# A graph network kernel on one core: slots of the first layer packed across blocks, and gathers awaited in groups

**Trace summary.** How to read it: one execution, slowest core, us unless ns; L and a number is a source line. 1 busy time by engine, 2 the same in 40 slices (tenths; PEclk the granted TensorE clock), 3 DMA queues, 4 the chain that set the end, 5 groups by cost and what they waited for, 6 DMA issues and landing times. The chain is left out here.

```text
span 9871.3 us, 222692 instructions
## 1 busy us (share of the span) xinstructions
PE 6693.5 (68%) x64938; PEld 5429.0 (55%) x64939; DVE 7560.3 (77%) x21630; ACT 5670.9 (57%) x12253; POOL 6532.5 (66%) x5762
## 2 busy tenths in 40 slices
PE   3893896466665666655666658878878867567775
PEld 2892895355454455544555545555555543266665
DVE  9779776577777677776777789989989980288886
ACT  4224226466665566665666659979979960044443
POOL 0777762177776777767777748858858861277776
PEclk8555556678887788887888889999999998788887
DMA  0110115532322323232222322212212226332323
GB/s 18 56 52 8 57 53 183 186 52 53 52 53 45 51 53 52 52 48 49 53 52 52 52 52 58 57 43 60 60 42 59 57 80 234 120 53 54 54 54 51
DMA packets 423323, 633.77 MB, mean 64 GB/s; under 512 B 275624, under 2 KB 332418, under 8 KB 399514
## 3 DMA queue, kind: packets, MB, share of 16 engines
q0 software_dynamic: 192912, 386.73, 18.8%
q1 hardware_dynamic: 162912, 160.51, 5.2%
q10 hardware_dynamic: 67401, 85.32, 2.5%
HBM read 529.07 MB, written 104.66 MB: 64 GB/s over the span
## 5 line engine op out<-in xcount | busy, mean ns | idle before, releaser
L898 POOL DMA_INDIRECT l_land<-table,l_words x3744 | 3589.1, 959 | 1167.5 <-issue 1155.6
L1796 POOL DMA_INDIRECT ell<-gat_stage_pay,gat_stage_at x816 | 1658.5, 2033 | 261.9 <-issue 248.4
L1475 PE MATMUL left_product_ps<-k_w,messageT 128*128 128x128 f32 x5616 | 1040.0, 342 | 530.1 <-ACT messageT L1510 529.4
L1475 PEld LDWEIGHTS left_product_ps<-k_w,messageT 128*128 128x128 f32 x5616 | 877.2, 238 | 735.4 <-ACT messageT L1510 734.4
L1469 PE MATMUL left_turned_ps<-ident,message 128*128 128x128 f32 x2808 | 559.4, 334 | 752.6 <-DVE message L1601 752.5
L1891 ACT COPY gat_probT<-gat_ps 128x512 f32<-128x512 f32 (+1 forms) x2100 | 1017.5, 552 | 76.7 <-PE gat_ps L1836 64.8
L244 POOL DMA_INDIRECT ell<-pay,position x816 | 842.5, 1032 | 289.9 <-issue 280.5
L2347 PE MATMUL rel_ps<-relation_parts,hot 128*128 128x128 bf16 x11328 | 790.0, 241 | 335.0 <-DVE hot L2448 334.0
L2347 PEld LDWEIGHTS rel_ps<-relation_parts,hot 128*128 128x128 bf16 x11328 | 767.9, 110 | 357.2 <-DVE hot L2448 356.1
L1526 ACT ACTIVATE weighed<-kept,l_prob 128x128 f32 x2784 | 889.3, 391 | 59.1 <-ACT l_prob L964 58.8
L1469 PEld LDWEIGHTS left_turned_ps<-ident,message 128*128 128x128 f32 x2808 | 387.2, 173 | 852.1 <-DVE message L1601 849.2
(11 more groups left out here) (350 smaller groups left out, 15433.1 us busy)
## 6 DMA issues: line engine op xcount, KB each, us to landing
gcn_edges<-counts SPq DMA_DIRECT2D x50, 1600.0 KB, 7.8
l_land<-table,l_words POOLq DMA_INDIRECT x3744
rows<-low_dram SPq DMA_DIRECT2D x34, 1536.0 KB
counts<-pair_turned_sb ACTq DMA_DIRECT2D x12, 3200.0 KB
logs<-pair_logs ACTq DMA_DIRECT2D x12, 3200.0 KB, 18.2
ell<-pay,position POOLq DMA_INDIRECT x816
ell<-gat_stage_pay,gat_stage_at POOLq DMA_INDIRECT x816
l_words<-ell SPq DMA_DIRECT2D x476, 8.0 KB
```

The costliest lines, as they stand in the source:

```text
L898: pool.indirect_dma_start(self.land[:, p, s, :], None, table[:, :], bass.IndirectOffsetOnAxis(ap=self.words[:, p, s, 0:1], axis=0)).then_i ...
L1475: mm = pe.matmul(right_ps[:, k * H + j, :], messageT[:, k, j, :], k_w[:, :], start=True, stop=True)
L1796: pool.indirect_dma_start(c.ells[1][:, :], bass.IndirectOffsetOnAxis(ap=stage_at[n % 2][:, t:t + 1], axis=0), stage_pay[n % 2][:, t, :], N ...
```

**Old kernel.**

| what | value |
|---|---|
| median of three runs | 9868.61 us |
| profiled execution: its own time, its span | 9873.25 us, 9871.3 us |
| busy over the span | DVE 77%, PE 68%, POOL 66%, ACT 57% |
| stretch with the weighing of the first layer (`weighed`) | from the slice 1974 to 2221 us to the slice 5675 to 5922 us |
| reductions of `weighed` in a slice of 247 us there | 24 to 25, fewer (17 to 22) where hops begin and end |
| stretch 3500 to 4100 us: GpSimd's wait before gathers | 144.4 us over 474 gathers, all "issue" |
| same stretch: VectorE's wait for ScalarE's weighing | 28.1 us |
| same stretch: TensorE's granted clock by slice | 0.81 to 0.82 |

**Task.**

```python
def _L0_gnn_ref(entity_emb, edge_emb, q_w, k_w, edge_index, edge_type, _):
    head, tail = edge_index; rel = edge_emb[edge_type]; agg = entity_emb
    for _ in range(3):                                   # hops
        h, t = agg[head], agg[tail]
        att = jnp.sum((h @ q_w) * jnp.tanh(rel * t @ k_w), axis=1)
        w = softmax of att over the edges of one head    # max, exp, sum, divide
        summed = segment_sum(w[:, None] * rel * t, head)
        agg = summed / max(count, 1); agg = agg / max(norm(agg), 1e-12)
        out = out + agg + entity_emb
# third layer: h = gcn_conv(h, src, dst, W1, b1); h = gcn_conv(h, src, dst, W2, b2); then two dense layers
# gcn_conv (second): agg = segment_sum((feat * norm_src @ W)[src], dst); relu(agg * norm_dst + b)
```

**Patch.**

1. First layer: a block's first slot follows directly on the last of the block before, so that one body may hold the last slots of one block and the first of the next. Each block visits every body that it touches; slots of the other block are masked. The number of bodies is that of all slots by eight; the number of softmax visits is the number of bodies plus 24.
2. The class `Running` (kept in the kernel before for another layer) replaces `Softmax` in the first layer: the maximum is taken by the fused instruction that masks the scores, one ScalarE instruction gives all exponentials, and the rescaling of `total` is fused with its addition.
3. The loops of VectorE and ScalarE go by blocks with the first visit ahead of the loop, and `right` is released once per body.
4. The plan words and the pair counts take the offset of a block within its first body into account.
5. Second convolution: the result is written to HBM in seven parts as they are made, and TensorE waits for the 25 gathers in groups of five.

```diff
-                step(V.tensor_scalar(nb_i[:, :], degree_ps[:, :], 1.0, float(H - 1), ALU.max, ALU.add))
 ...
+                else:
+                    step(V.tensor_scalar(nb_f[:, :], degree_ps[:, :], 1.0, None, ALU.max))
 ...
+                    step(V.tensor_scalar(c.plans[0][:, 2 * NB:2 * NB + 1], end_f[:, NB - 1:NB], 1.0, None, ALU.add))
+                    step(V.scalar_tensor_tensor(out=end_f[:, :], in0=end_f[:, :], scalar=1.0, in1=base_f[:, :],
+                                                op0=ALU.add, op1=ALU.subtract))
 ...
-        soft = Softmax(nc, ctx, top, "l0", 1)
+        soft = Running(nc, ctx, top, "l0")
 ...  ScalarE
+                    with act.Fori(0, NB) as b:
+                        many, first = stream.visits(act, b)
+                        seen = act.snap(hop * (all_bodies + (NB - 1)) + first + b)
 ...
+                        visit(n0, seen)
+                        with act.Fori(1, many) as i:
+                            for k in range(HALVES):
+                                tanh(n0 + i, k)
+                            move_kinds(m0 + i + 2)
+                            move_messages(n0 + i + 1, 0)
+                            act.wait_ge(weighed_ready[0], seen + i)
+                            keep(n0 + i + 1, 0)
+                            soft.exponentials(act, seen + i)
+                            act.wait_ge(soft.prob_ready, seen + i + 1)
+                            weigh(n0 + i, 0)
+                            move_messages(n0 + i + 1, 1)
+                            weigh(n0 + i, 1)
+                            act.wait_ge(weighed_ready[1], seen + i)
+                            keep(n0 + i + 1, 1)
 ...  VectorE
+                def block_of(hop, b, first_of_all):
 ...
+                    if not first_of_all:
+                        collect(seen)
+                        v.drain()
+                        soft.extend(total[:, :], part[:, :])
+                        finish_block((b + (-1)).with_bounds(min_val=0, max_val=NB - 1))
+                    soft.begin(lefts[:, bass.ds(b, 1)])
+                    V.memset(total[:, :], 0.0)
+                    v.drain()
+                    soft.mark(c.iota_row)
+                    score(n0)
+                    V.tensor_tensor(soft.absent[:, 0:S], soft.absent[:, 0:S],
+                                    ahead[:, bass.ds(b, 1), :].rearrange("p a s -> p (a s)"), ALU.max)
+                    v.drain()
+                    soft.scores()
+                    with v.Fori(1, many) as i:
 ...
+                        v.sem_inc(right_free, 1)
+                        kinds(body, w0 + i + 2, m0 + i + 2)
+                        messages(body + 1, n + 1, m0 + i + 1, 0)
+                        v.drain()
+                        soft.mark(c.iota_row)
+                        collect(seen + i)
+                        score(n)
+                        soft.extend(total[:, :], part[:, :])
+                        soft.scores()
+                        messages(body + 1, n + 1, m0 + i + 1, 1)
 ...  second convolution
-                pool.wait_ge(second_out, 16)
-                gather_rows(pool, z, c.perms[0], c.table_h, work, second_in)
+                pool.wait_ge(second_out, 16 * BANKS)
+                for b in range(NB):
+                    pool.indirect_dma_start(work[:, b, :], None, c.table_h[:, :],
+                                            bass.IndirectOffsetOnAxis(ap=c.perms[0][:, b, 0:1], axis=0)
+                                            ).then_inc(second_in[b // GROUP_OF], 16)
 ...
+                        if part and j % GROUP_OF == 0:
+                            pe.wait_ge(second_in[j // GROUP_OF], 16 * min(GROUP_OF, NB - j))
 ...
-                act.wait_ge(second_kept, BANKS)
-                act.dma_start(c.table_h[0:z.rows, :].rearrange("(b p) d -> p b d", p=P),
-                              res[:, :, :]).then_inc(second_out, 16)
+                for t in range(BANKS):
+                    act.wait_ge(second_kept, t + 1)
+                    act.dma_start(c.table_h[columns_of(t), :].rearrange("(b p) d -> p b d", p=P),
+                                  res[:, 4 * t:min(4 * t + 4, NB), :]).then_inc(second_out, 16)
```

More of the change, by code:

```diff
@@ L13 @@
 HALF_BITS = 15
+SLOT_BITS = 3
 BLANKS = 16
@@ L476, in _ @@
                 v.wait_ge(most_ready, q + 1)
-                step(V.tensor_scalar(nb_i[:, :], degree_ps[:, :], 1.0, float(H - 1), ALU.max, ALU.add))
[L478 to L485, removed]
+                if q:
+                    step(V.tensor_scalar(nb_i[:, :], degree_ps[:, :], 1.0, float(H - 1), ALU.max, ALU.add))
+                    step(V.tensor_scalar(halves_i[:, :], nb_i[:, :], 2, None, ALU.arith_shift_right))
+                    step(V.tensor_copy(nb_f[:, :], halves_i[:, :]))
+                    step(V.tensor_scalar(nb_i[:, :], nb_f[:, :], 1.0, None, ALU.add))
+                    step(V.tensor_scalar(nb_i[:, :], nb_i[:, :], 1, None, ALU.arith_shift_right))
+                    step(V.tensor_copy(nb_f[:, :], nb_i[:, :]))
+                else:
+                    step(V.tensor_scalar(nb_f[:, :], degree_ps[:, :], 1.0, None, ALU.max))
                 step(V.tensor_tensor_scan(end_f[:, :], nb_f[:, :], zero[:, 0:1].to_broadcast([P, NB]), 0.0,
@@ L492, in _ @@
                 step(V.tensor_reduce(first_slot[:, :], block_hot[:, :, :], AX.X, ALU.add))
-                step(V.scalar_tensor_tensor(out=first_slot[:, :], in0=first_slot[:, :], scalar=float(S * P),
+                step(V.scalar_tensor_tensor(out=first_slot[:, :], in0=first_slot[:, :], scalar=float(S * P if q else P),
                                             in1=rank_lo[:, :], op0=ALU.mult, op1=ALU.add))
@@ L498, in _ @@
                                 ALU.add).then_inc(places_ready, 1)
[L500 to L507, removed]
+                if q:
+                    V.tensor_copy(c.plans[1][:, 2 * NB:2 * NB + 1], end_f[:, NB - 1:NB])
+                    step(V.tensor_copy(nb_i[:, :], base_f[:, :]))
+                    many = halves_i
+                else:
+                    step(V.tensor_copy(halves_i[:, :], end_f[:, :]))
+                    step(V.tensor_scalar(halves_i[:, :], halves_i[:, :], SLOT_BITS, None, ALU.arith_shift_right))
+                    step(V.tensor_copy(c.plans[0][:, NB:2 * NB], base_f[:, :]))
+                    step(V.tensor_scalar(nb_i[:, :], c.plans[0][:, NB:2 * NB], SLOT_BITS, None, ALU.arith_shift_right))
+                    step(V.tensor_copy(end_f[:, :], halves_i[:, :]))
+                    step(V.tensor_copy(base_f[:, :], nb_i[:, :]))
+                    step(V.tensor_scalar(c.plans[0][:, 2 * NB:2 * NB + 1], end_f[:, NB - 1:NB], 1.0, None, ALU.add))
+                    step(V.scalar_tensor_tensor(out=end_f[:, :], in0=end_f[:, :], scalar=1.0, in1=base_f[:, :],
+                                                op0=ALU.add, op1=ALU.subtract))
+                    step(V.tensor_copy(full_i[:, :], end_f[:, :]))
+                    many = full_i
                 step(V.tensor_scalar(nb_i[:, :], nb_i[:, :], HALF_BITS, None, ALU.logical_shift_left))
-                step(V.tensor_tensor(c.plans[q][:, 0:NB], nb_i[:, :], halves_i[:, :], ALU.bitwise_or))
+                step(V.tensor_tensor(c.plans[q][:, 0:NB], nb_i[:, :], many[:, :], ALU.bitwise_or))
                 v.sem_inc(plan_ready, 1)
@@ L747, in block, with visits @@
                 eng.snap((word >> HALF_BITS).with_bounds(min_val=0, max_val=most)))
+    def visits(self, eng, b):
+        most = self.z.bodies
+        word = eng.value_load(self.plan[0:1, bass.ds(b, 1)], min_val=1, max_val=(1 << 31) - 1)
+        many = (word & ((1 << HALF_BITS) - 1)).with_bounds(min_val=1, max_val=most)
+        return eng.snap(many), eng.snap((word >> HALF_BITS).with_bounds(min_val=0, max_val=most))
     def second(self, eng, b):
@@ L1078, in count_pairs @@
         sem = top.sem
-        plan_i, plan_j = sb("pair_plan_i", [P, PAIRS], I32), sb("pair_plan_j", [P, PAIRS], I32)
+        many_i, plan_j = sb("pair_many_i", [P, 2 * PAIRS], I32), sb("pair_plan_j", [P, PAIRS], I32)
+        offset_i, before = sb("pair_offset_i", [P, NB], I32), sb("pair_before", [P, 2 * PAIRS])
+        lead, ahead = sb("pair_lead", [P, 2]), sb("pair_ahead", [P, 2, GROUP])
         groups_f, ends_f = sb("pair_groups_f", [P, PAIRS]), sb("pair_ends_f", [P, PAIRS])
@@ L1272, in _ @@
                 V = nc.vector
-                V.tensor_scalar(plan_i[:, :], c.plans[0][:, 0:NB:2], (1 << HALF_BITS) - 1, None, ALU.bitwise_and)
+                V.memset(many_i[:, :], 0)
                 V.memset(few[:, :], FEW)
                 V.memset(degree[:, :], 0.0)
+                V.memset(before[:, :], 0.0)
                 v.drain()
-                V.tensor_copy(groups_f[:, :], plan_i[:, :])
-                V.tensor_copy(degree[:, 0:NB], c.degs[0][:, :])
+                V.tensor_scalar(many_i[:, 0:NB], c.plans[0][:, 0:NB], (1 << HALF_BITS) - 1, None, ALU.bitwise_and)
```

(129 more changed lines are left out.)

8 lines of the change are left out of this document (3 added, 5 removed).

**Effect.** Run time went down by 3.0%.

The kernel after takes 9576.78 us (median of eight runs, 9573.92 to 9582.86) against 9871.05 us for the kernel before on the same chip: ratio 0.9702, 95% interval 0.9692 to 0.9713, some 294 us less. The profiled execution's span is 9577.5 us against 9871.3 us.

The account below looks back on a forecast made before the run. It took the first layer's chain of visits, no longer GpSimd's gathers, as the bound after the change: 9868.6 - 200 (first layer) - 25 (second convolution) + 15 (stalls) is about 9660 us, range 9540 to 9810 us.

Parts of the forecast that it names:

- Number of bodies: First layer: packing the slots removes each block's round-up, leaving 105 or 106 bodies of 116, 300 us of gathers in all.
- The chain of a visit: First layer: scores, weighing, reduction, products and small steps; 9.9 us for a block's first visit, 8.0 otherwise, 1090 us per hop.
- The gain of a hop, 70 us: First layer: 1090 us of chain against 1160 us before leaves 70 us per hop, 200 us in three.
- 1160 us before: First layer: the hop's time before the change, with a body of eight gathers taking 10.0 us and 116 bodies per hop.
- The 15 us that it allowed in all for extra stalls: Added to the forecast time: 15 us for extra stalls where two limits lie close together.
- The chain, no longer the gathers, sets the end: First layer after the change: the chain's 1090 us per hop, above 1055 us of gathers, sets the pace.
- The second convolution, 25 us: Second convolution: 20 of 25 gathers no longer precede the sums, 25 us at 1.25 us each.
- The way to the other side: First layer: waits between engines add 1 us per visit, hop 1220 us, kernel 10030 us; chance of slower 0.08.

**Why the prediction was right.**

**The main cause.** The gain is the ten bodies fewer per hop, 80 indirect gathers at a pitch of 1.25 us, and it could be had only because the fused softmax shortened each visit by about 1.35 us at the same time. The fused softmax alone gave 21 us (9846 against 9867 us). Packing with the old softmax, and with the third layer's part in it, made the kernel 230 us slower (10097 us). Together, with the third layer's 30 us, they gave 294 us (9577 us). Before, GpSimd's gathers paced the first layer (1189 us from first to last in a hop, 1.27 us a gather). With 106 bodies and 130 visits they take 1102 us, and the chain of visits (10.1 us across a border between two blocks, 7.4 us behind it and 7.9 us elsewhere, 1060 us in sum) lies directly under them. The reordered loops, with a block's first visit ahead of the loop, were not run by themselves, so their share is not known.

**Number of bodies: right.** The prediction expected 105 or 106 bodies from half a body lost per block; the gathers fell by 240 in three hops, which makes 106.

**The chain of a visit: right in kind, and its total right partly by luck.** The prediction summed it from rows of the kernel before at 9.9 us for a border and 8.0 us for other visits (its terms add up to 8.0, though its text says 8.1), 1090 us a hop. It took the products at a pitch of 0.21 us; its rows show only that one is busy for 0.29 us, but in the trace they do start 0.21 us apart. The loop took 1084 to 1088 us a hop. But the chain alone would take 1060 us: the visit behind a border takes 7.4 us and not 8.0, the others take 7.9, and there are 129 steps between 130 scores. The other 28 us were waits for gathers, which the prediction's 1090 us did not hold. Two errors of nearly the same size cancelled.

**The gain of a hop, 70 us: mis-sized.** The term that was off is the "1160 us before", 116 bodies at 10.0 us, the pitch of undisturbed gathers. The loop before really took 1176.7 us from first to last score, since 936 gathers had a mean pitch of 1.271 us and not 1.25: some 10 us a hop were stalls and the rest longer gathers. So a hop's loop won 88 to 92 us. The three won 272 us, 8 us were lost ahead of the loops and between them, and the first layer won 264 us where the prediction had 200 (its own 70 us a hop make 210). The 15 us that it allowed in all for extra stalls were not needed: the waits were larger, 28 us a hop, but the chain was priced too high by about as much. The gain was 294 us where 209 were forecast: 64 of the 85 us between them lie in the first layer, 15 in this allowance and 5 in the third layer.

**"The chain, no longer the gathers, sets the end": half right.** With an eighth of the gathers left out, 134 us of gathers a hop, the kernel won only 64 us; with half of the weighted sum's reduction left out, 0.84 to 0.88 us in each of 130 visits, it won only 61 us. Either cut alone gives about 21 us a hop. Blocks of five visits run at the chain (41.2 us), most blocks of six at the gathers (51.2 us against a chain of 49.1).

**The second convolution, 25 us: near.** It gave 29.7 us by the trace, and 30 us were lost when its old single store and single wait were put back. The 20 gathers taken from in front were priced right; the store in parts, which the prediction left out, brought the other 4.7 us.

**The way to the other side: a real one, by another mechanism.** The prediction feared 1 us more per visit through waits between the engines, 10030 us in all. Packing with the old softmax comes out there: about 1.35 us more per visit, 10097 us. But the time lies in VectorE's own small steps and not in waits: ScalarE's weighing starts as soon behind the scores and takes as long, 2.93 us. What decided between gain and loss was a quantity of about one microsecond in a chain of eight.

On reading such a bound: the Trainium skill, page "Perfetto Trace Analysis", section "What 'DMA-bound' means", says that an issuing engine whose track is solid with DMA slices is bound by making descriptors and not by moving data. The trace agrees as far as it goes: in the first layer of the kernel before, GpSimd showed gathers of 0.96 us with only 0.30 us of issue between them, while the DMA engines of that stretch were busy for 0.21 to 0.32 of the time. What fills the 0.96 us no run here shows.

**What to carry to other kernels.**

When work is packed tighter, count both things that it changes: units fetched and units visited. Here fetches fell by 9% and visits rose by 12%, on different engines, and the change paid only with a shorter visit. For such a loop, sum the pacing engine and the closed chain separately, and price each where it runs undisturbed for long: the gathers by their mean pitch in a kernel that they pace (1.262 us with the fused softmax alone, so 855 pitches are 1079 us), the chain by its median visits (1060 us). The distances to the measured stretches (1102 us of gathers, 1088 us of scores), 23 and 28 us, are about what a cut of the other can give; the two cuts gave 20 and 21 us. Two parts of one change may be worth 21 us and less than nothing alone and 264 us together, so try them together before one is dropped.

**What the runs showed of the hardware.**

Indirect gathers on GpSimd lengthen beside some VectorE work. From 3300 to 3900 us of the kernel after, the 86 gathers that overlap the instruction that writes `hot` (two inputs in SBUF, bf16 output) take 1.07 us on average and the other 383 take 0.95 us; all 33 gathers over 1.1 us are among the 86. In the same stretch of the kernel before it was 0.99 us against 0.95 us and only 6 were over 1.1 us, and with the fused softmax alone 0.96 against 0.95. So it depends on when the two meet. In the whole second hop of the kernel after, 147 such gathers cost some 16 us, against some 9 us before. That is of the size of the 20 us a hop that either cut gave, but small against the 88 us of the change, and no experiment tested it. The Trainium skill, page "SBUF — State Buffer", section "SBUF: two separate sides", says that a VectorE operation with two SBUF inputs holds the port pair that it shares with GpSimd against a GpSimd operation that reads SBUF. That would account for the long gathers; the trace agrees only in part, since 47 of the 86 gathers beside such operations stay under 0.98 us.
